# Routing of a mixture of experts: which engine empties the shared banks, makes the weights and scans the counts

**Profile.** How to read it: one execution, slowest core, us unless ns; L and a number is a source line. 1 busy time by engine, 2 the same in 40 slices (tenths; PEclk the granted TensorE clock), 3 DMA queues, 4 the chain that set the end, 5 groups by cost and what they waited for, 6 DMA issues and landing times. The chain is left out here.

```text
span 1575.3 us, 38532 instructions
## 1 busy us (share of the span) xinstructions
PE 1485.2 (94%) x15044; PEld 1414.8 (90%) x15044; DVE 929.5 (59%) x1716; ACT 798.8 (51%) x1400; POOL 378.3 (24%) x407
## 2 busy tenths in 40 slices
PE   7999999999999999999999998789999999967992
PEld 5999999999999999999999998669999999845782
DVE  4555555555545545546546556238888898854226
ACT  4555455556545545545545644235665556530324
POOL 1110110110110101101111111025444444336545
PEclk8999999999999999999999999789999999976996
DMA  6201101011011011011011012453222222240655
GB/s 207 61 1 50 30 18 48 17 31 48 7 41 48 0 48 48 0 48 48 0 48 48 0 41 54 104 140 99 74 67 64 59 66 73 64 184 17 174 138 216
DMA packets 102288, 99.62 MB, mean 63 GB/s; under 512 B 27104, under 2 KB 95456, under 8 KB 102240
## 3 DMA queue, kind: packets, MB, share of 16 engines
q1 hardware_dynamic: 99168, 94.75, 20.4%
q0 software_dynamic: 3072, 4.20, 1.7%
HBM read 74.46 MB, written 34.21 MB: 69 GB/s over the span
## 5 line engine op out<-in xcount | busy, mean ns | idle before, releaser
L624 DVE TENSOR_TENSOR a_mix_lo<-a_ps_mix,a_mix_hi 128x512 fp32r<-128x512 f32 x256 | 174.2, 691 | 224.4 <-ACT a_mix_hi L503 224.1
L428 PE MATMUL a_ps_qk<-a_xT_hi,a_wqk_hi 128*128 128x256 f32 x1024 | 298.3, 291 | 2.5 <-POOL a_xT_lo L298 2.4
L428 PE MATMUL a_ps_qk<-a_xT_hi,a_wqk_lo 128*128 128x256 f32 x1024 | 290.1, 283 | 0.0
L428 PE MATMUL a_ps_qk<-a_xT_lo,a_wqk_hi 128*128 128x256 f32 x1024 | 289.6, 283 | 0.0
L382 PE MATMUL a_ps_out<-a_wvo,a_mix_hi 128*128 128x256 f32 x1024 | 286.2, 279 | 0.0
L384 PE MATMUL a_ps_out<-a_wvo,a_mix_lo 128*128 128x256 f32 x1024 | 286.2, 279 | 0.0
L383 PE MATMUL a_ps_out<-a_wvo,a_mix_hi 128*128 128x256 f32 x1024 | 285.9, 279 | 0.0
L475 ACT ACTIVATE carried<-a_ps_qk 128x512 f32<-128x512 f32 x256 | 152.7, 596 | 257.5 <-PE a_ps_qk L428 255.6
L503 ACT ACTIVATE a_mix_hi<-a_ps_mix 128x512 fp32r<-128x512 f32 x256 | 148.7, 593 | 176.3 <-PE a_ps_mix L368 175.5
L306 POOL TENSOR_TENSOR a_x_hl<-carried,a_x_hl 64x1024 fp32r<-64x1024 f32 x32 | 77.3, 2416 | 536.9 <-ACT a_x_hl L517 536.9
L428 PEld LDWEIGHTS a_ps_qk<-a_xT_hi,a_wqk_hi 128*128 128x128 f32 x1024 | 196.2, 192 | 5.0 <-issue 2.7
(11 more groups left out here) (251 smaller groups left out, 3226.9 us busy)
## 6 DMA issues: line engine op xcount, KB each, us to landing
carried<-x SPq DMA_DIRECT2D x32, 256.0 KB, 4.1
m_more<-packed SPq DMA_DIRECT2D x10, 640.0 KB, 5.6
carried<-packed SPq DMA_DIRECT2D x7, 640.0 KB, 4.8
a_xT_raw<-xT SPq DMA_DIRECT2D x16, 256.0 KB, 2.7
a_y_and_res<-x SPq DMA_DIRECT2D x16, 256.0 KB, 2.8
x<-a_y_and_res SPq DMA_DIRECT2D x16, 256.0 KB, 2.2
l_x_nat<-x SPq DMA_DIRECT2D x16, 256.0 KB, 2.9
l_x_res<-x SPq DMA_DIRECT2D x16, 256.0 KB, 3.2
```

What stands on the lines that cost most here:

```text
L428: last = pe.matmul(dst, w, v[:, c, :], start=(n == 0), stop=(n == 3 * KC - 1))
L624: dve.tensor_tensor(lo, src, hi, ALU.subtract).then_inc(mix_lo_done, 1)
```

**Old kernel.**

| what | value |
|---|---|
| median of three runs | 1570.2 us (1569.92 to 1575.11) |
| profiled execution | 1577.12 us, span 1575.3 us |
| PE, DVE, ACT, POOL busy | 94%, 59%, 51%, 24% |
| the mixture in the span | from about 1394 us to the end |
| granted TensorE clock, 1394 to 1405.5 us | 0.82 |
| granted TensorE clock, 1405.5 to 1415 us | 0.65 |
| granted TensorE clock, 1415 to 1430 us | 0.84 |
| granted TensorE clock, 1430 to 1451 us | 0.50 |
| granted TensorE clock, 1455.5 to 1500 us | 1.00 |

**Task.**

```python
logits = xt @ gate_w.T                       # 4096 tokens, 16 experts
scores = jnp.sqrt(jax.nn.softplus(logits))
_, idx = jax.lax.top_k(scores + gate_b, 2)
w = jnp.take_along_axis(scores, idx, axis=1)
w = w / jnp.sum(w, axis=1, keepdims=True)
e = idx.reshape(-1)
onehot = jax.nn.one_hot(e, E, dtype=jnp.int32)
pos = jnp.sum(onehot * (jnp.cumsum(onehot, axis=0) - 1), axis=1)
valid = pos < CAP                            # 128 places for each expert
...
g = jnp.einsum('ecd,eid->eci', buf, W1)
u = jnp.einsum('ecd,eid->eci', buf, W3)
out = jnp.einsum('eci,edi->ecd', jax.nn.silu(g) * u, W2)
y = (out[e, posc] * (w.reshape(-1) * valid)[:, None]).reshape(T, K, D).sum(axis=1)
shared = (jax.nn.silu(xt @ Ws1.T) * (xt @ Ws3.T)) @ Ws2.T
x = layernorm(x + y + shared)
```

**Patch.** ScalarE empties every bank of the shared up products: it applies the activation to the gate parts and copies the linear parts into columns of the input that are no longer needed; VectorE multiplies both later, from SBUF. VectorE also makes the two weights of each token (sum over experts, division, split in two parts), which GpSimd made before; GpSimd makes the fields alone, and clears part of the shared buffer at the beginning. The counts are scanned directly from PSUM: a matrix of -1 for the tokens that are not earlier takes the place of the one that counts earlier tokens, so that the running counts need no subtraction, and the second product is written in the order of the scan. TensorE computes nine shared pieces ahead of the count, four ahead of the plan and two behind it; nine are left for the expert loop.

```diff
+            sp.wait_ge(h_done, 2 * GROUPS)
...
+            pool.memset(counted_after[:, :], 0.0).then_inc(consts, 1)
+            pool.wait_ge(consts, E + 4)
+            pool.affine_select(out=counted_after[:, :], in_=counted_after[:, :], compare_op=ALU.is_ge, fill=-1.0,
                                base=-1, pattern=[[1, P]], channel_multiplier=-1).then_inc(consts, 1)
...
-            def over_experts(out, v):
-                n = E // 2
-                then(tree[:, :, 0:n], v[:, :, 0:n], v[:, :, n:2 * n], ALU.add)
-                while n > 2:
-                    n //= 2
-                    then(tree[:, :, 0:n], tree[:, :, 0:n], tree[:, :, n:2 * n], ALU.add)
-                then(out.unsqueeze(2), tree[:, :, 0:1], tree[:, :, 1:2], ALU.add)
             def field(k, n, value):
                 then(fields[:, k, :, n, :], chosen[:, k, :, :], experts(value), ALU.mult)
-            def raw_weight(k):
+            def names(k):
                 pool.wait_ge(chosen_done, k + 1)
-                then(t1[:, :, :], score[:, :, :], chosen[:, k, :, :], ALU.mult)
-                over_experts(raw_w[:, k, :], t1[:, :, :])
-            def names(k):
                 field(k, 0, token[:, :])
                 field(k, 1, choice[:, k:k + 1].to_broadcast([P, TILES]))
-            def final_weight(k):
-                if k == 0:
-                    pool.wait_ge(route_parts, 2)
-                then(raw_w[:, k, :], raw_w[:, k, :], inv_total[:, :], ALU.mult)
-                then(w_hi[:, k, :], raw_w[:, k, :], ones[:, 0:TILES], ALU.mult)
-                then(raw_w[:, k, :], raw_w[:, k, :], w_hi[:, k, :].bitcast(F32), ALU.subtract)
+            def weight_fields(k):
                 field(k, 2, w_hi[:, k, :].bitcast(F32))
                 field(k, 3, raw_w[:, k, :])
                 pool.sem_inc(route_parts, 1)
-            raw_weight(0)
             names(0)
-            raw_weight(1)
-            pool.tensor_tensor(total[:, :], raw_w[:, 0, :], raw_w[:, 1, :], ALU.add).then_inc(route_parts, 1)
             names(1)
-            final_weight(0)
-            final_weight(1)
-            pool.memset(h_sh[64:P, 1, :], 0.0).then_inc(h_cleared, 1)
-            pool.wait_ge(h_cleared, 2)
+            pool.wait_ge(route_parts, 1)
+            weight_fields(0)
+            weight_fields(1)
...
-                    before_g, before_j = (q - UPS) // 3, (q - UPS) % 3
-                    if before_j == 0:
-                        pe.wait_ge(g_acted, 2 * before_g + 1)
-                    else:
-                        pe.wait_ge(h_done, 2 * before_g + before_j)
+                    pe.wait_ge(up_read, 4 * ((q - UPS) // 3) + (1, 2, 4)[(q - UPS) % 3])
...
-                for n, lhs in enumerate((before, ones)):
-                    last = pe.matmul(banks[:, COUNT + n, :], lhs[:, :], pick[:, :, :], start=True, stop=True)
+                for n, (lhs, order) in enumerate(((counted_after, "p t e -> p t e"), (ones, "p t e -> p e t"))):
+                    last = pe.matmul(banks[:, COUNT + n, :], lhs[:, :], pick[:, :, :].rearrange(order), start=True, stop=True)
...
-            for q in range(5):
+            for q in range(9):
                 up(q)
             count()
-            for q in range(5, 9):
+            for q in range(9, 13):
                 up(q)
-            for c in range(4):
+            for c in range(2 * CHUNKS):
                 plan_chunk(c)
-            up(9)
-            for c in range(4, 8):
-                plan_chunk(c)
-            for q in range(10, 13):
+            for q in range(13, IN_EXPERTS):
                 up(q)
-            q = 13
+            q = IN_EXPERTS
...
-                nc.scalar.activation(h_sh[:, 0, BLOCK * g:BLOCK * (g + 1)], up_bank(g, 0), ACT.Silu).then_inc(g_acted, 1)
-            def gate_rest(g):
+                nc.scalar.activation(h_sh[:, 0, BLOCK * g:BLOCK * (g + 1)], up_bank(g, 0), ACT.Silu).then_inc(up_read, 1)
+            def read_rest(g):
+                some = slice(BLOCK * g, BLOCK * (g + 1))
                 act.wait_ge(up_filled, 3 * g + 3)
-                nc.scalar.activation(h_sh[0:64, 1, BLOCK * g:BLOCK * (g + 1)], up_bank(g, 2)[64:P, :], ACT.Silu) \
-                    .then_inc(g_acted, 1)
+                nc.scalar.activation(xT[:, 0, some], up_bank(g, 1), ACT.Copy).then_inc(up_read, 1)
+                nc.scalar.activation(h_sh[0:64, 1, some], up_bank(g, 2)[64:P, :], ACT.Silu).then_inc(up_read, 1)
+                nc.scalar.activation(xT[0:64, 1, some], up_bank(g, 2)[0:64, :], ACT.Copy).then_inc(up_read, 1)
...
-            gate_main(0)
-            gate_rest(0)
-            gate_main(1)
-            act.wait_ge(counted, 1)
-            nc.scalar.activation(counts[:, :, :].rearrange("p e t -> p t e"),
-                                 banks[:, COUNT + 1, :].rearrange("p (t e) -> p t e", e=E), ACT.Copy) \
-                .then_inc(route_act, 1)
-            nc.scalar.activation(queue[:, :, :], banks[:, COUNT, :], ACT.Copy).then_inc(route_act, 1)
-            gate_rest(1)
-            gate_main(2)
-            gate_rest(2)
-            gate_main(3)
+            for g in range(4):
+                gate_main(g)
+                read_rest(g)
+            gate_main(4)
             act.wait_ge(planned, 2 * CHUNKS)
             nc.scalar.activation(plan[:, :, :], banks[:, PLAN, 0:FIELDS * E], ACT.Copy).then_inc(route_act, 1)
-            gate_rest(3)
-            gate_main(4)
+            read_rest(4)
...
-            def gated_main(g):
+            def gated(g):
                 some = slice(BLOCK * g, BLOCK * (g + 1))
-                dve.wait_ge(g_acted, 2 * g + 1)
-                dve.wait_ge(up_filled, 3 * g + 2)
-                dve.tensor_tensor(h_sh[:, 0, some], up_bank(g, 1), h_sh[:, 0, some], ALU.mult).then_inc(h_done, 1)
-            def gated_rest(g):
-                some = slice(BLOCK * g, BLOCK * (g + 1))
-                dve.wait_ge(g_acted, 2 * g + 2)
-                dve.tensor_tensor(h_sh[0:64, 1, some], up_bank(g, 2)[0:64, :], h_sh[0:64, 1, some], ALU.mult) \
+                dve.wait_ge(up_read, 4 * (g + 1))
+                dve.tensor_tensor(h_sh[:, 0, some], xT[:, 0, some], h_sh[:, 0, some], ALU.mult).then_inc(h_done, 1)
+                dve.tensor_tensor(h_sh[0:64, 1, some], xT[0:64, 1, some], h_sh[0:64, 1, some], ALU.mult) \
...
-            gated_main(0)
-            gated_rest(0)
-            gated_main(1)
-            dve.wait_ge(route_act, 4)
+            for k in range(2):
+                then(dve.tensor_tensor(t5[:, :, :], score[:, :, :], chosen[:, k, :, :], ALU.mult))
+                then(dve.tensor_reduce(raw_w[:, k, :], t5[:, :, :], AX.X, ALU.add))
+            then(dve.tensor_tensor(total[:, :], raw_w[:, 0, :], raw_w[:, 1, :], ALU.add))
+            then(dve.reciprocal(inv_total[:, :], total[:, :]))
+            then(dve.tensor_tensor(raw_w[:, :, :], raw_w[:, :, :], inv_total[:, :].unsqueeze(1).to_broadcast([P, 2, TILES]),
+                                   ALU.mult))
+            then(dve.tensor_tensor(w_hi[:, :, :], raw_w[:, :, :], ones[:, 0:2 * TILES].rearrange("p (k t) -> p k t", k=2),
+                                   ALU.mult))
+            dve.tensor_tensor(raw_w[:, :, :], raw_w[:, :, :], w_hi[:, :, :].bitcast(F32), ALU.subtract) \
+                .then_inc(route_parts, 1)
+            dve.wait_ge(counted, 1)
             then(dve.tensor_tensor_scan(running[:, :, :].rearrange("p e t -> p (e t)"),
                                         go_on[:, :, :].rearrange("p e t -> p (e t)"),
-                                        counts[:, :, :].rearrange("p e t -> p (e t)"), 0.0, ALU.mult, ALU.add))
-            then(dve.tensor_tensor(running[:, :, :], running[:, :, :], counts[:, :, :], ALU.subtract))
-            dve.wait_ge(route_act, 5)
-            then(dve.tensor_tensor(queue[:, :, :], queue[:, :, :], running[:, :, :].rearrange("p e t -> p t e"), ALU.add))
-            dve.wait_ge(route_parts, 1)
-            dve.reciprocal(inv_total[:, :], total[:, :]).then_inc(route_parts, 1)
-            queue_place(0)
-            queue_place(1)
-            gated_rest(1)
-            for c in range(4):
-                one_hots(c)
-            gated_main(2)
-            gated_rest(2)
-            for c in range(4, 2 * CHUNKS):
-                one_hots(c)
-            dve.wait_ge(route_act, 6)
+                                        banks[:, COUNT + 1, :], 0.0, ALU.mult, ALU.add))
+            then(dve.tensor_tensor(queue[:, :, :], banks[:, COUNT, :].rearrange("p (t e) -> p t e", e=E),
+                                   running[:, :, :].rearrange("p e t -> p t e"), ALU.add))
+            for k in range(2):
+                queue_place(k)
+                for c in range(CHUNKS):
+                    one_hots(k * CHUNKS + c)
+            dve.wait_ge(route_act, 4)
             dve.tensor_copy(fetch_at[:, :], plan[:, 0, :]).then_inc(targets_done, 1)
             then(dve.tensor_scalar(unfilled[:, :], plan[:, 1, :], 0.0, FAR, ALU.is_equal, ALU.mult))
```

(37 more changed lines are left out.)

**Forecast.** The prediction took the road to the expert plan, with GpSimd last in its waits, as the bound. Gains of 10 - 1 + 2.9 = 11.9 us, less about 1 for the gates, gave 1559.3 us, range 1553 to 1566.

**After the run.** New time over old: 0.9911, so faster.

The changed kernel takes 1557.24 us (median of five runs, 1554.34 to 1557.77) against 1570.2 us: a ratio of 0.9911 with an interval of 0.989 to 0.9932, which is 14.0 us less (the two medians differ by 13.0). Six later runs of it gave a ratio of 0.9900 (0.9879 to 0.9921).

What follows compares the result with a forecast made beforehand.

Steps and rivals of the forecast that it cites:

- The main cause: In routing, ahead of the experts: the plan ends between 1433 and 1440, likeliest 1437.5 instead of 1447.56, 10 us early.
- VectorE's weights: In routing, right after VectorE's last choice at 1411.1: four passes of 0.7 us and five small ones, ready at about 1415.7.
- The last of GpSimd's fields held until VectorE's one-hots end: In routing, ahead of the plan: four fields can pass before or between the one-hots, the last waits until about 1431.
- The order of TensorE: In the expert loop: two shared products (1.72 us each) leave it, and 2 x (4.14 - 2.7) = 2.9 us come back.
- 1 us lost to the three shared banks that ScalarE empties ahead of the first expert: Between plan and first expert: ScalarE empties three shared banks (3 x 0.6 us) ahead of that expert's copy, 1 us lost.
- 1 us to the eight shared gates that VectorE makes behind the plan: After the plan, beside the fetches: VectorE makes eight shared gates in one stretch, about 1 us lost.
- The other side: Around the plan: GpSimd stopped wholly, late fields cost 8 us, gates delay first fetches by 5.5; 0.04 chance of slower.

**Why the prediction was right in its time, and where its steps missed.**

Forecast were 1559.3 us and a range of 1553 to 1566; 1557.24 was measured. The main cause is as argued: the plan of the experts (which token goes to which place, made by TensorE in two halves of 32 small products) comes out of routing sooner. Counted from the start of the mixture it ends after 40.4 instead of 52.8 us, and the sends (GpSimd adding the experts' results to the buffer in HBM) end after 112.2 instead of 128.6. Two parts of the change, the weights on VectorE and TensorE's new order, make most of it: with the weights back on GpSimd and TensorE's old order together, the kernel took 1571.11 us and the gain fell from 14.0 to 3.5 us.

- **VectorE's weights.** Forecast: ready 4.6 us after VectorE's last choice, that is 20.9 us after the start. Measured: 5.0 and 21.5. They cost VectorE's path little: with GpSimd making them VectorE waited 3.56 to 4.97 us for TensorE's count instead, and its one-hots (the matrices of the places, one input of the plan) began 24.4 to 25.5 us after the start, against 25.2. Moving the weights alone, in the kernel before, brought 6.1 us by the ratio. With the rest of the change in place, GpSimd making the weights again cost 2.2 and 2.5 us at the end of the sends in two executions in which its small steps came ahead of VectorE's one-hots, and 7.2 us in one in which they came behind.
- **The last of GpSimd's fields held until VectorE's one-hots end.** This step failed. The fields (token, choice and weight) are the other input of the plan, and the prediction let the last one wait until about 36 us after the start. The one-hots ran as forecast (25.2 to 36.7 us after the start), but all four weight fields were done at 27.3: two beside the scan and the sum behind it, in 1.06 us each, and the last beside the one-hots in 1.92 us. VectorE gave way as well: the four one-hots in which that field fell took 5.51 us, the next four 4.63. In its place the second half of the plan waited 1.59 us for the fifth one-hot, started at 33.4 and then took 7.02 us at half clock. So the plan was 12.4 us early and not 10.
- **The order of TensorE.** It was priced in the expert loop: 2.9 us for two products less. The loop gave 3.3. No term of its own had what the order does inside the plan: in the old order a product of the shared expert between the halves cost 3.57 us at half clock. Nor had the clock one: the first half ran at a granted clock of 1.00 in 4.43 us, where it had taken 7.04 us before. With the old order alone put back, the plan ended 2.4 us and the sends 6.4 us later, and the kernel took 1565.97 us (ratio to before 0.9956), in a second set 1563.16 (0.9931).
- **1 us lost to the three shared banks that ScalarE empties ahead of the first expert, and 1 us to the eight shared gates that VectorE makes behind the plan.** Both mis-sized: from the plan to the first expert product it takes 8.6 us instead of 9.3, so this stretch got shorter. TensorE waits 2.1 us for the fetched rows there, and ScalarE's banks are emptied within that wait. With the gates moved into the expert loop TensorE waited 0.5 us for the rows, then 1.3 us for ScalarE; the first expert product came 0.4 us earlier, and the time was unchanged (1557.37 us).
- **The other side**, 1572 us if GpSimd were stopped wholly by VectorE's products of two SBUF tiles: the stop is real, but in these runs it lasted about one VectorE instruction at a time. GpSimd steps of 0.25 us took 1.11 us each beside one-hots of about 1.2 us. The 6.05 us field of the kernel before sat through four one-hots; why that one did and the later ones didn't stays open. The Trainium skill, page "SBUF — State Buffer", section "Who interferes with whom", says that a VectorE instruction with two SBUF inputs contends with a GpSimd instruction that reads SBUF, and calls the port pair that the two share an exclusive lock; the 1.11 us agree with it.

By the profile the terms add to 12.4 (plan) + 0.7 (to the experts) + 3.3 (loop) - 1.1 (the last pass, 53.0 instead of 51.9 us, 52.2 in a second profile) = 15.3 us; the ratio says 14.0 (10.7 to 17.3). The forecast had 10.9. That it came near has some luck in it: the plan and the stretch behind it gave more than forecast, the last pass took 1.1 us back that no term had, and the profile of the kernel before is of a long execution (1577.12 us, where its times run from 1567.1 to 1578.5). Which single part of the emptied banks and of the scan makes the 3.5 us that stay with both main parts undone was not tried.

**What to carry to other kernels.**

Where two engines make inputs of one product and get in each other's way, putting the short step on the engine that is already on the path can be worth more than its own time: here 5 us of weights on VectorE filled a wait for TensorE's count, and took a race away that cost 2.2 to 2.5 us in two executions and 7.2 us in a third. Where a run of small products falls to half clock, keep full-width products ahead of it or behind it, and none between: here a full-width product in the slow stretch cost 3.57 instead of 1.72 us. When times of a variant fall into two groups, take profiles until each group has one, before their median is read.

**What was not expected of the hardware.**

- A clock that rose earlier made a kernel longer. With GpSimd making the weights, the granted clock from 3 to 6 us after the start was 0.95 in one execution and 0.50 in two; TensorE's first nine products took 17.33 us there and 18.67 and 18.72 here, and the mixture was about 6 us longer with the shorter start, as it let VectorE's one-hots begin before GpSimd's small steps. The steps also took 1.11 us each in the kernel with both parts undone, where the one-hots began at 24.4 us too. The changed kernel had either start, with the plan ending at 40.4 us each time.
- TensorE's granted clock was 0.50 over all of the second half of the plan, behind a pause of only 1.59 us; in a second profile of the same kernel it fell earlier, inside the first half (0.75 over its last 24 products). With the old order it fell to 0.50 in the middle of small products that had waited 0.22 us in one place. Both halves of the plan have 32 products of 64 columns; the time was 4.43 us for the one and 7.02 us for the other.
- GpSimd's first three fetches took 1.65, 1.86 and 1.48 us beside VectorE's gates and 1.21, 0.97 and 0.95 us without them.
